# A four-layer graph network on one core: the loops of all five engines written out

### What is the reference?

```python
edge_index = jnp.stack([src, dst])
h = jnp.maximum(_layernorm(x), 0.0)
x = x + _L0_gnn_ref(h, edge_index, edge_weight, ...)   # messages x[dst] * f(weight), summed by src, MLP
h = jnp.maximum(_layernorm(x), 0.0)
x = x + _L1_gnn_ref(h, edge_index, ...)                # two attention layers, 1 head
h = jnp.maximum(_layernorm(x), 0.0)
x = x + _L2_gnn_ref(h, edge_index, edge_attr_64, ...)  # MLP of (x[src], edge state), mean by dst, MLP
h = jnp.maximum(_layernorm(x), 0.0)
x = x + _L3_gnn_ref(h, edge_index, ...)                # attention, 8 heads

# the edge part of an attention layer
logit = jax.nn.leaky_relu(a_src[src] + a_dst[dst], NEG_SLOPE)
m = jax.ops.segment_max(logit, dst, num_segments=n)
e = jnp.exp(logit - m[dst])
alpha = e / jax.ops.segment_sum(e, dst, num_segments=n)[dst]
x_att = jax.ops.segment_sum(h[src] * alpha[:, None], dst, num_segments=n) + bias[l]
```

### Which lines change?

Every loop of the five programs, but for those that were plain already, is run by Python while the program is built. The round's number is then an integer: addresses, slices and wait values become constants, and there is no branch. The addresses that come from memory (the node tile of each edge tile) are still loaded into registers. Conditions such as `known(n, 1)` are decided when the program is built. The waits, their order, the work and the buffers are the same.

```diff
 def looped(eng, n, body):
 
-    body(0, True)
-    with eng.Fori(1, n) as i:
-        body(i, False)
+    for i in range(n):
+        body(i, i == 0)
+
+
+def written_out(n, body):
+
+    looped(None, n, body)
...
-                        with pool.Fori(0, last) as i:
+                        for i in range(0, last):
                             for h in range(2):
                                 scatter(i, h, 1, SC)
                         scatter(last, 0, 1, SC)
...
-                        unroll = 5
-                        assert NB2 // 2 % unroll == 0
-                        looped(dve, NB2 // 2 // unroll,
-                               lambda i, first: [slot_round(i * unroll + k, 0, loop_b, (i * unroll + k) * 12, True)
-                                                 for k in range(unroll)])
+                        for i in range(NB2 // 2):
+                            slot_round(i, 0, loop_b, i * 12, True)
...
-                        with dve.Fori(1, CHUNKS) as c:
-                            with dve.Fori(0, NB2 // 2) as i:
+                        for c in range(1, CHUNKS):
+                            for i in range(NB2 // 2):
                                 slot_round(i, c, loop_c, c * (NB2 * 6) + i * 12 - NB2 * 6, False)
...
                 def _(pool):
-                    with pool.Fori(0, ITERS) as i:
+                    for i in range(0, ITERS):
                         for h in range(2):
                             pool.wait_ge(scaled[h], i * 4 + 4)
...
         def each_half(eng, body):
 
-            for q in range(DEEP):
-                body(0, q, q)
-            with eng.Fori(1, ROUNDS - 1) as r:
-                for q in range(DEEP):
-                    body(r, q, r * DEEP + q)
-            for q in range(DEEP):
-                body(ROUNDS - 1, q, (ROUNDS - 1) * DEEP + q)
+            for n in range(HALVES):
+                body(n // DEEP, n % DEEP, n)
...
-                    each_half(dve, half)
+                    for n in range(HALVES):
+                        half(n // DEEP, n % DEEP, n)
```

More of the change, by code:

```diff
@@ L366, in body @@
                                     sp.wait_ge(scattered[h], i * (16 * SC))
-                                if h and isinstance(i, int) and i:
+                                if h and i == scatter_rounds - 1:
                                     at = WHOLE - (EC - SC)
@@ L376, in _ @@
                         pad_messages(0, part)
-                        with sp.Fori(1, scatter_rounds - 1) as i:
+                        for i in range(1, scatter_rounds - 1):
                             body(i, False)
@@ L477, in _ @@
                         body(0, True)
-                        with pe.Fori(1, NF // 2 - 1) as i:
+                        for i in range(1, NF // 2 - 1):
                             body(i, False)
@@ L565, in rounds @@
                                 body(0, True)
-                            with act.Fori(max(lo, 1), hi) as i:
+                            for i in range(max(lo, 1), hi):
                                 body(i, False)
@@ L616, in count_round @@
                                                 ALU.is_equal, ALU.add, accum_out=count[0][:, bass.ds(b, 1)]).then_inc(loop_a, 1)
-                        looped(dve, NB2 // 2, count_round)
+                        written_out(NB2 // 2, count_round)
                         dve.wait_ge(loop_a, NB2)
@@ L1250, in _ @@
                     body(0, False)
-                    with dve.Fori(1, ITERS - 1) as i:
+                    for i in range(1, ITERS - 1):
                         body(i, False)
@@ L1295, in _ @@
                     body(0, False)
-                    with pe.Fori(1, ITERS - 1) as i:
+                    for i in range(1, ITERS - 1):
                         body(i, False)
@@ L1436, in body @@
                                 onehot_here(i, by_vector[1])
-                    looped(dve, rounds, body)
+                    written_out(rounds, body)
                 @block.tensor
```

### Where does the old version spend its time?

The page is one execution under the profiler, slowest core; times in us unless marked ns, Lnnn a source line. Parts: engine busy times, 40 slices in busy tenths (PEclk is TensorE's granted clock), DMA queues, the critical chain, the costliest instruction groups (busy, mean ns, idle before and its releaser), DMA issues. The chain is left out here.

```text
span 7257.4 us, 88298 instructions
## 1 busy us (share of the span) xinstructions
PE 3326.1 (46%) x17453; PEld 2967.5 (41%) x17454; DVE 3204.0 (44%) x9795; ACT 1670.3 (23%) x4197; POOL 4932.3 (68%) x5158
## 2 busy tenths in 40 slices
PE   5000001544444954444434444437777775444443
PEld 2000001444444944444434444426767664444443
DVE  8777721323233653333353333354333337444445
ACT  7000001221212842222232222233222224000000
POOL 2677776777777727777747777746777761777775
PEclk9555555666666975565565555557666767666666
DMA  7233333444444824444424444424444431444443
GB/s 245 93 114 114 114 113 101 156 155 158 152 159 152 271 73 131 131 135 131 131 86 136 131 131 131 133 67 141 134 136 134 134 111 46 130 134 132 129 132 106
DMA packets 509663, 951.16 MB, mean 131 GB/s; under 512 B 204459, under 2 KB 240795, under 8 KB 509464
## 3 DMA queue, kind: packets, MB, share of 16 engines
q1 hardware_dynamic: 351448, 646.06, 26.1%
q0 software_dynamic: 158144, 304.31, 16.6%
HBM read 678.22 MB, written 275.17 MB: 131 GB/s over the span
## 5 line engine op out<-in xcount | busy, mean ns | idle before, releaser
L1467 POOL DMA_INDIRECT edge_buf<-node_table,ixr x1664 | 1571.7, 945 | 616.3 <-issue 507.7
L1467 POOL DMA_INDIRECT Y<-node_table,ixr x1664 | 1569.9, 943 | 520.1 <-issue 519.2
L1154 DVE TENSOR_TENSOR ACC<-ACC,bank 128x129 f32 (+1 forms) x3328 | 971.7, 292 | 1008.8 <-PE bank L1138 461.4
L1633 PE MATMUL bank<-adc,turned_buf 128*128 x2496 | 341.0, 196 | 1469.8 <-DVE z L1587 539.0
L1322 POOL DMA_INDIRECT layer_messages<-edge_buf,ixr x832 | 808.7, 972 | 290.5 <-issue 262.9
L445 POOL DMA_INDIRECT edge_records<-edge_buf x782 | 763.5, 976 | 255.3 <-issue 244.9
L1633 PEld LDWEIGHTS bank<-adc,turned_buf 128*128 128x128 bf16 x2496 | 257.5, 103 | 1599.5 <-issue 1545.2
L1138 PE MATMUL bank<-Y 128*128 128x129 f32 (+1 forms) x3328 | 765.0, 421 | 157.3 <-ACT Y L1619 90.8
L1138 PE MATMUL bank<-edge_buf,Y 128*128 128x129 f32 (+1 forms) x3328 | 761.8, 419 | 130.1 <-ACT edge_buf L1619 99.7
L1138 PEld LDWEIGHTS bank<-Y 128*128 128x128 f32 x3328 | 715.2, 323 | 180.5 <-issue 87.8
L1138 PEld LDWEIGHTS bank<-edge_buf,Y 128*128 128x128 f32 x3328 | 710.5, 322 | 155.8 <-DVE ACC L1154 136.0
(11 more groups left out here) (300 smaller groups left out, 5353.2 us busy)
## 6 DMA issues: line engine op xcount, KB each, us to landing
Y<-onehots SPq DMA_DIRECT2D x416, 512.0 KB, 3.5
turned_buf<-onehots_turned SPq DMA_DIRECT2D x312, 256.0 KB
edge_buf<-edge_records SPq DMA_DIRECT2D x208, 288.0 KB, 2.9
layer_messages<-ACC SPq DMA_DIRECT2D x28, 2112.0 KB
onehots<-Y SPq DMA_DIRECT2D x104, 512.0 KB, 2.7
XI<-layer_messages SPq DMA_DIRECT2D x84, 528.0 KB, 4.6
edge_records<-XI SPq DMA_DIRECT2D x1, 29952.0 KB
onehots_turned<-turned_buf SPq DMA_DIRECT2D x104, 256.0 KB
```

Source lines behind the costliest of these rows:

```text
L1154: nc.vector.tensor_tensor(acc, acc, places.at(q, j, w), ALU.add).then_inc(added, 1)
L1467: pool.indirect_dma_start(ring[q][:, j, 0:w], None, table, bass.IndirectOffsetOnAxis(ap=ixr[q][:, j:j + 1], axis=0)).then_inc(rows_in[q], 16)
L1633: ins = nc.tensor.matmul(picks(q)[:, j * 6 * heads:(j + 1) * 6 * heads], ohbT[q][:, j * P:j * P + P], adc[:, bass.ds(at[j] * (6 * heads), ...
```

### What were the times without the change?

| what | value |
|---|---|
| median of three runs | 7258.81 us (7255.74 to 7259.23) |
| the profiled execution's own time | 7259.12 us |
| its span | 7257.4 us |
| mean granted TensorE clock | 0.644 of full speed |
| instructions | 88,298 |
| GpSimd (POOL) busy | 4932.3 us, 68% of the span |
| TensorE (PE) busy | 3326.1 us, 46% |
| VectorE (DVE) busy | 3204.0 us, 44% |
| ScalarE (ACT) busy | 1670.3 us, 23% |
| DMA moved | 951.16 MB, mean 131 GB/s |

### What happened to the run time?

Run time stayed within half a per cent, down by 0.22%.

Over 22 runs of each the kernel after takes 7241.74 us (7238.27 to 7244.11) and the kernel before 7257.6 us (7255.72 to 7262.21): ratio 0.9978, 95% interval 0.9971 to 0.9984, so 16 us less. The profiled execution's span is 7239.5 us, mean granted TensorE clock 0.65 (0.644 before).

A forecast was written before the change was run, and what follows sets the result against it. GpSimd's rate of sending indirect transfers was taken to bound the kernel. From 7259 us, 17 us of GpSimd's excess idle time and 3 us elsewhere were to go, giving 7239 us, 8 times in 10 between 7195 and 7285.

The forecast's parts named there:

- The likeliest case: Whole kernel: faster by over 0.2%, chance 0.50, against 0.32 for within 0.2% and 0.18 for slower by over 0.2%.
- What bounds the kernel: GpSimd's issue of indirect transfers: 4713.8 us busy, about 0.30 us idle after each; loop work is done during earlier gathers.
- Where the gain would come from: GpSimd's idle time above the fixed step, 70 us over three groups of transfers, of which a quarter, 17 us, returns.
- 16 us in the last attention pass: GpSimd's gathers in the last pass: 269.9 us idle where the second pass had 253.9, an excess of about 16 us.
- 37 in the message scatters: GpSimd's 832 message scatters: 290.5 us idle against 254, about 37 us excess, 27 of it a wait for VectorE.
- 17 in the record scatters: GpSimd's 782 record scatters: 255.3 us idle against 239, an excess of about 17 us.
- The rest may give 3 us: VectorE's rounds ahead of the first scatter and the pass by source, where TensorE is busy nearly throughout: perhaps 3 us.
- The way to the other side: Longer instruction stream makes engines stop for code; ten 8.6 us stops on GpSimd cost 86 us, ending at 7325 us.

### Why the prediction landed, and which of its steps failed

**The cause.** The gain of 16 us comes from two loops of VectorE in which that engine's own sequencer was on the critical path: the slot rounds of the setup, 12 short instructions each, ahead of the first record scatter (6.2 us), and the pass by source (9.4 us). There its branches and its register arithmetic for addresses and wait values stood ahead of work that other engines waited for. With these two written out and every other loop kept, the kernel took 7241.6 us, ratio 0.9977; with everything written out but these two it took 7259.19 us, ratio 1.0001.

**The total was right, by luck.** Forecast were 7239 us, between 7195 and 7285; measured 7241.74. The likeliest case was said to be faster by over 0.2%, and 0.22% came, between 0.16 and 0.29. The sum behind it was wrong in both its terms.

**What bounds the kernel: right.** It was said that GpSimd's indirect transfers pace most of the kernel at 0.94 us busy and 0.30 us idle each, and that loop work on GpSimd is done underneath. The idle time of all 3,328 gathers is 1136.4 us before and 1137.7 after. With everything written out but VectorE's two loops, 16,779 instructions fewer to run, with their branches, changed nothing that was measured. The Trainium skill's "Runtime: NRT & Kernel Launch", in "Instruction fetch mechanics", says that a taken branch to code outside the loaded window makes the engine wait for a fetch, and that this is one reason why kernels prefer full unrolling. No run here shows such a wait: with 24 turns of the slot rounds in place of 4, and 6 in place of 13 in the pass by source, the instruction queues moved the same 71 packets.

**Where the gain would come from: wrong.** 17 of the forecast's 20 us were to come back from idle time of GpSimd above the steady 0.305 us a transfer: 16 us in the last attention pass, 37 in the message scatters, 17 in the record scatters. None did: 269.9 us are 270.0 in the last pass, 290.5 are 290.9, and 255.3 are 255.4. An excess over a steady step is no loop work merely because a loop is there; 27 us of it was a wait for VectorE, as the forecast itself said, and the first 8.6 us of the record scatters a wait for ScalarE.

**"The rest may give 3 us": the failed term.** It gave 15.6. The pass by source was put aside because TensorE is busy nearly throughout. It is, 201.5 of 220.9 us, but the other 9% are waits, and 15.0 us of them ended with VectorE's sums. With VectorE's two loops alone written out 6.0 us were left of these 15.0, and the pass took 210.75 us in place of 220.8. The setup's slot rounds were given next to nothing without a look at their length; the first five, written out ahead of the loop and so with constants, take 4.05 us where the later ones take 4.27 and, at a turn, 4.65 or more, which was there to be read. Two wrong terms, 17 instead of 0 and 3 instead of 15.6, happened to add up.

**The way to the other side: it didn't come.** It was that engines would stop for code, ten stops of 8.6 us each. The instruction queues went from 71 packets and 0.80 MB to 397 and 4.52 MB, and the kernel with nearly all of that code (389 packets) and none of the gain is at ratio 1.0001. The Trainium skill's "Runtime: NRT & Kernel Launch", in "Instruction fetch mechanics", says that the sequencer fetches the next block while it runs the current one, and that crossing a block is mostly hidden; by these runs, the trace agrees. The 8.6 us taken as an example of a stop for code were a wait for ScalarE's copy: the same idle time stands there in all five kernels, 8.5 to 8.8 us.

**What a loop cost where it counted.** With one slot round a turn in place of five, and two rounds a turn in the pass by source in place of one, the first scatter came 5.1 us later and the pass by source was 1.8 us shorter. That gives 0.25 to 0.27 us a turn, and 0.22 us a slot round and 0.54 to 0.59 us a round of the pass by source for values from registers. In the pass by source the 12 steps from round to round come to about 12 x (0.25 + 0.59) = 10.1 us; with VectorE's two loops alone written out the pass was 10.05 us shorter. In the setup, where a turn of the kernel before has five rounds, the 20 rounds of the loop took 6.5 us more than 20 rounds with constants: 20 x 0.22 = 4.4 us for registers, 1.4 us at the entry and the three turns back, 0.4 to 0.5 us each, and 0.8 us behind the third round of each five. Why a turn costs over 0.4 there and 0.27 with one round a turn, and what the third round has, stays open. The larger part of both is arithmetic, not branches. VectorE's record of a compare-and-branch lasts 56 ns here (50 to 74), and what follows it starts 0.2 to 0.3 us behind its start. The Trainium skill's "Advanced Engine Details and Errata", in "Control Flow Timing", has 108 ns for a compare-and-branch; what was measured here decides for this kernel.

**Open.** Some 2.8 us between the two spans lie behind the pass by source. The kernels whose passes there are written out need 4710.8 and 4710.9 us for this part, those with loops 4713.6, 4712.3 and 4712.3. Most of it is in one place: ahead of the last attention pass GpSimd waits 175.5 us before and 172.9 after, in node stages that have no loops in either kernel. In the three other kernels, two of them with loops, it waits 172.8 to 173.0 us. So most of the 2.8 us belongs to the one profiled execution of the kernel before and not to the change. The 1.5 us between the others, 4710.8 or 4710.9 without loops and 4712.3 with them, are too small to be told from noise by one profile of each.

### What carries over to other kernels?

In this kernel a loop cost time only where two things met: the engine had nothing under way to hide the loop's work (short instructions, each waiting for the one before, or a turn that delays an address load of 1.1 us in front of a one-hot), and the engine that sets the pace waited for it. The 150 later slot rounds, which run beside GpSimd's scatters, have the first without the second: written out they took VectorE 609 us in place of 720, and the kernel no less time for it. So look for rounds that are peeled beside rounds that are not, and compare their lengths, and look at what the bounding engine waits for even when it is 90% busy. Writing out two such loops, 647 instructions of 17,427, brought the whole gain here; GpSimd's loops around indirect transfers of 0.94 us each could have stayed.

### What did the runs show of the hardware?

- The counting loop of the setup turns 24 times on VectorE with instructions of 1.03 us that wait only for the one before the last. VectorE's idle time in it is 0.0 us before and after, where the slot rounds, with instructions of 0.16 to 0.47 us in steps that each wait for the one before, pay for every turn. Groups of VectorE from 27 to 76.5 us, before and then after:

```profile
L615 DVE TENSOR_SCALAR_CACHE_REDUCE XI<-Y,iota_row 128x784 bf16<-128x784 bf16 x50 | 47.6, 1026 | 0.0
```

```profile
L619 DVE TENSOR_SCALAR_CACHE_REDUCE XI<-Y,iota_row 128x784 bf16<-128x784 bf16 x50 | 47.6, 1023 | 0.0
```

- The load of 16 addresses from on-chip memory (SBUF) into registers takes VectorE's sequencer 1.1 us (1.10 to 1.35 us in 28 loads), four times the turn of the loop, and it stays when everything is written out.
- VectorE's turn is three records, mostly of 40, 56 and 62 to 98 ns. The record behind the branch starts 0.2 to 0.3 us behind the branch's start. How the 0.25 to 0.27 us that a turn costs divide over these isn't shown.
- TensorE's compare-and-branch lasts longer, 208 ns in the median of 13 in the pass by source. Writing out TensorE's loop too didn't shorten the round: 15.06 us with that loop kept, 15.14 without, and 15.89 and 16.02 us where VectorE's is a loop.
